# Layer 1 of a two-layer attention kernel ordered by pairs of row blocks instead of by groups of heads

**Profile.** How to read it: one execution, slowest core, us unless ns; L and a number is a source line. 1 busy time by engine, 2 the same in 40 slices (tenths; PEclk the granted TensorE clock), 3 DMA queues, 4 the chain that set the end, 5 groups by cost and what they waited for, 6 DMA issues and landing times.

```text
span 988.9 us, 18881 instructions; the slowest of 8 cores (980.2 to 988.9 us)
## 1 busy us (share of the span) xinstructions
PE 922.7 (93%) x7131; PEld 305.5 (31%) x7131; DVE 774.7 (78%) x1992; ACT 620.4 (63%) x822; POOL 314.3 (32%) x356
## 2 busy tenths in 40 slices
PE   1989999999999999999999999999999999999997
PEld 0223333333323333223333334433343222322322
DVE  4877788898868998678988667778798988688553
ACT  0167777788847888568877763245544555556675
POOL 5113345474633646445521212245510001011100
PEclk9669999999969999589999989999999999999998
DMA  5000023610000101001107022215555454563560
GB/s 144 0 1 2 2 35 62 154 31 18 16 17 12 28 21 13 12 29 38 22 15 168 1 74 59 72 43 121 121 122 122 122 122 122 121 142 86 119 150 8
DMA packets 27154, 63.51 MB, mean 64 GB/s; under 512 B 10344, under 2 KB 10692, under 8 KB 26904
## 3 DMA queue, kind: packets, MB, share of 16 engines
q1 hardware_dynamic: 19448, 54.11, 23.1%
q0 software_dynamic: 7616, 8.19, 4.0%
HBM read 60.37 MB, written 1.88 MB: 63 GB/s over the span
## 4 chain that ended last, share of the span: by engine, by line
PE 76%; DVE 14%; ACT 4%; issue 3%; DMA 1%; POOL 1%; SPq 0%; ACTq 0%; DVEq 0%; POOLq 0%
PE P L1089 21%; PE P L996 13%; PE P L1066 8%; DVE maxes L1514 6%; PE P L1113 6%; PE P L1008 6%; PE P L1044 4%; DVE junk L1537 3%; PE P L1173 3%; PE P L1082 3%; ACT probs L1347 2%; PE P L1049 2%; PE P L1015 2%; PE P L1150 1%; PE P L1205 1%
## 5 line engine op out<-in xcount | busy, mean ns | idle before, releaser
L1347 ACT ACTIVATE probs<-P 128x896 f32<-128x896 f32 (+1 forms) x560 | 479.3, 878 | 219.2 <-PE P L1066 128.3
L1514 DVE TENSOR_REDUCE maxes<-P 128x1 f32<-128x392 f32 (+1 forms) x800 | 402.2, 557 | 77.6 <-PE P L996 76.0
L1089 PE MATMUL P<-probs,vals 128*17 128x224 f32 (+2 forms) x3048 | 284.2, 446 | 0.2 <-ACT probs L1347 0.2
L1537 DVE CUSTOM_DVE_ANT_1 junk<-P,mstage 112x392 bf16<-112x392 f32 x448 | 232.1, 563 | 55.0 <-PE P L1008 49.3
L996 PE MATMUL P<-keys,q_stack 24*128 24x392 f16 (+1 forms) x800 | 192.5, 357 | 13.4 <-DVE maxes L1514 3.4
L996 PEld LDWEIGHTS P<-keys,q_stack 24*128 24x128 f16 (+1 forms) x800 | 57.6, 92 | 240.1 <-DVE maxes L1514 131.8
L1049 PE MATMUL P<-q_two,keys 25*128 25x448 f16 x672 | 128.7, 376 | 0.0
L1008 PE MATMUL P<-keys,q_stack 48*112 48x392 f16 x448 | 94.8, 372 | 11.7 <-DVE maxes L1537 9.1
L1066 PE MATMUL P<-bstage,flip 112*56 112x448 f16 (+1 forms) x616 | 94.6, 391 | 0.0
L830 POOL TENSOR_SCALAR high<-projected,marks 128x448 f16<-128x448 f32 (+1 forms) x33 | 45.5, 1379 | 130.8 <-ACT projected L1356 130.3
L1089 PEld LDWEIGHTS P<-probs,vals 128*17 128x17 f32 x3048 | 51.1, 96 | 92.9 <-issue 71.5
(11 more groups left out here) (155 smaller groups left out, 814.6 us busy)
## 6 DMA issues: line engine op xcount, KB each, us to landing
mstage<-t_bf SPq DMA_DIRECT2D x64, 343.0 KB
bstage<-t_hi SPq DMA_DIRECT2D x12, 514.5 KB
bstage<-t_lo SPq DMA_DIRECT2D x12, 514.5 KB
mstage<-t_back SPq DMA_DIRECT2D x8, 686.0 KB
lone<-t_lone SPq DMA_DIRECT2D x16, 257.2 KB
rwide<-d_rden POOLq DMA_DIRECT2D x12, 224.0 KB, 5.4
sums<-d_rden POOLq DMA_DIRECT2D x11, 224.0 KB, 5.3
wg<-in_wg POOLq DMA_DIRECT2D x6, 386.0 KB, 5.6
```

The lines of the kernel that those rows point to most:

```text
L1089: last = mm(P[32 * h:32 * h + HD + 1, PV, own], table[:, kt, h, :], probs[:, REAL[s] % 3, h, own], start=kt == 0 and part == 0, stop=kt == ...
L1347: A(probs[:, n % 3, 2 * p:2 * p + 2, 0:w], P[:, bank:bank + 2, 0:w], ACT.Exp).then_inc(exp_done, 1)
L1514: V.tensor_reduce(out=maxes0[0:size, unit.i % 2, t, HALVES[r], c:c + 1], in_=P[0:size, bank_of(job), 0:HALF], op=ALU.max, axis=AX.X).then_ ...
L1537: V.tensor_tensor_reduce(out=junk[:, PLAN.nth[job] % 3, 0:KC].rearrange("q (n a) -> q n a", n=W), in0=P[0:QT, bank_of(job), 0:KC].rearrang ...
```

**Old kernel.**

| | us |
|---|---|
| time, median of 3 runs | 993.19 (991.33 to 995.96) |
| span of the profiled execution, slowest core | 988.9 (cores 980.2 to 988.9) |
| PE busy | 922.7 (93%) |
| DVE busy | 774.7 (78%) |
| ACT busy | 620.4 (63%) |
| POOL busy | 314.3 (32%) |
| chain that ended last | PE 76%, DVE 14%, ACT 4%, issue 3% |

**Reference program.**

```python
# layer 1, x is (2, 128, 56, 56); 8 heads of 16, keys and values from the 3x3 stride-2 pooled x (784 tokens)
px = avg_pool_3x3_s2(x)
qt = conv1x1(x, w_qs, b_qs); kt = conv1x1(px, w_qs, b_qs); vt = conv1x1(px, w_vs, b_vs)
pi = softmax(mix_w @ mean(qt))                      # two mixtures of 8 channels for each head
attn = softmax(q @ k2 / temperature)                # for each (head, mixture)
out = sum over the mixtures of pi * (attn @ vt)
x = bn(conv1x1(out, w_out)) + x
# layer 2, 8 heads of 16, 3136 tokens
xn = (x - mean(x, axis=1)) / sqrt(var(x, axis=1) + eps) * gamma
q, k, v = split(w_qkv @ xn)
sim = q @ k * scale + bias                          # bias: a small network over relative positions
out = w_out @ (softmax(sim) @ v) + x
```

**Modification.** The 28 units of layer 1 go by pairs of row blocks outside, by groups of heads inside: blocks 0 and 1 for all four groups, then 2 and 3, 4 and 5, and 6 alone. The block of rows u is finished with unit `FINAL[u]` (6, 7, 14, 15, 22, 23, 27). Its layer norm and keys of layer 2 follow, and the first layer-2 unit's maxima are dealt to the steps as their keys come: those of quarters 0 and 1 and 2 within layer 1, those of quarter 3 in the bridge, which has 13 steps. All four groups' keys, values, weights and biases of layer 1 are kept at once (in what was the second buffer of layer 2's keys and values, and in `lone`, which is then cleared in the bridge); groups 1 to 3 are projected in steps -5 to 30. The output's `lnt` buffer is free for layer norm, so the output goes through `rwide`.

```diff
-DIRECT, STAGGER = 23, 4
+DIRECT, STAGGER = 22, 3
-LAST0 = FIRST1 - ROWS8
-BRIDGE = 16
+LAST0 = 22
+BRIDGE = 13
+ROW_PAIRS = ((0, 1), (2, 3), (4, 5), (6,))
+ORDER0 = [(g, u, GROUPS0 * n + g) for n, rows in enumerate(ROW_PAIRS) for g in range(GROUPS0) for u in rows]
+FINAL = [ORDER0.index(next(o for o in ORDER0 if o[0:2] == (GROUPS0 - 1, u))) for u in range(ROWS8)]
+ENTER = {1: (None, None, -5, -4, 1), 2: (-8, 1, 8, 10, 18), 3: (4, 9, 22, 24, 30)}
...
-            self.g, self.u = i // ROWS8, i % ROWS8
+            self.g, self.u, self.pair = ORDER0[i]
...
-    gap = 7 if i < LAST0 - 5 else 4 if i < LAST0 - 2 else 3
+    gap = 5 if i < LAST0 - 6 else 4 if i < LAST0 - 3 else 3
...
     def normed_at(self, n):
-        at = STAGES[LAST0 + n]["projected"] + 1 + self.lag(n)
+        at = STAGES[FINAL[n]]["projected"] + (4 if FINAL[n] < LAST0 else 1) + self.lag(n)
...
             if unit.i == FIRST1:
-                at = END0 - 9
-                steps = BASE[FIRST1] - 1 - at
-                for k, what in enumerate(unit.work):
-                    ready = self.keys_at(chunk_of(KROWS * (what[2] + 1) - 1)) + 2
-                    self.pairs[max(at + k * steps // len(unit.work), ready), "a"].append((unit, k, what))
+                ready = [self.keys_at(chunk_of(KROWS * (c + 1) - 1)) + 3 for c in range(CHUNKS)]
+                for j in range(QUARTERS):
+                    own = [(k, what) for k, what in enumerate(unit.work) if what[2] // 2 == j]
+                    at, end = ready[2 * j + 1], (ready[3], ready[5], END0, BASE[FIRST1] - 1)[j]
+                    for n, (k, what) in enumerate(own):
+                        self.pairs[at + n * (end - at) // len(own), "a"].append((unit, k, what))
...
         for group in range(1, GROUPS0):
-            at = BASE[first_of(group).i - 3]
-            put(at, "b", "k", group, 0, 0)
-            put(at + 2, "b", "k", group, 1, 0)
-            put(at + 4, "b", "v", group, 0)
+            put(ENTER[group][2], "b", "k", group, 0, 0)
+            put(ENTER[group][3], "b", "k", group, 1, 0)
+            put(ENTER[group][4], "b", "v", group, 0)
...
-        keys0 = [keys[1][:, 0, k * NP:(k + 1) * NP] for k in range(2)]
-        vals0 = [vals[1][:, 7 * k:7 * k + 7, :, :] for k in range(2)]
+        keys0 = [keys[1][:, 0, k * NP:(k + 1) * NP] for k in range(GROUPS0)]
+        vals0 = [vals[1][:, 7 * k:7 * k + 7, :, :] for k in range(GROUPS0)]
...
+                if s == END0 + 2:
+                    pool.wait_ge(pv_done, REAL[END0])
+                    G.memset(lone[:, :, :], 0.0).then_inc(lone_blank, 1)
...
             def take_output(job):
-                if j >= 2:
-                    act.wait_ge(added, j - 1)
-                A(lnt[:, j % 2, :], P[:, bank_of(job), 0:QB], ACT.Copy, scale=bar[:, B_GBN:B_GBN + 1]).then_inc(y_taken, 1)
+                A(rwide_of(j), P[:, bank_of(job), 0:QB], ACT.Copy, scale=bar[:, B_GBN:B_GBN + 1]).then_inc(y_taken, 1)
```

More of the change, by code:

```diff
@@ L38 @@
 BSLOTS, MSLOTS = 3, 6
+JUNK = 3
 KROWS = 7
@@ L76 @@
 AHEAD = 1
-SUMS0, RDEN = 6, 4
+SUMS0, RDEN = 5, 4
 EARLY_STACKS = 3
-DIRECT, STAGGER = 23, 4
+DIRECT, STAGGER = 22, 3
 GROUPS0, GROUPS1 = 4, 2
 FIRST1 = GROUPS0 * ROWS8
-LAST0 = FIRST1 - ROWS8
-BRIDGE = 16
+LAST0 = 22
[4 more added lines that the diff above has]
+ENTER = {1: (None, None, -5, -4, 1), 2: (-8, 1, 8, 10, 18), 3: (4, 9, 22, 24, 30)}
+ENTER1 = {GROUPS0: (26, 33), GROUPS0 + 1: (36, 43)}
+WEIGH = {0: 10, 1: 10, 2: 10, 3: 14}
 class Unit:
@@ L223, in stages @@
     freed = STAGES[-2] if i > 1 else before
-    follow("widened", max(at["stored_back"] + gap, freed.get("projected", 0)))
-    follow("multiplied", at["widened"] + gap - (3 if gap == 7 and UNITS[i].u % 2 else 0))
+    follow("widened", max(at["stored_back"] + gap, freed.get("projected", 0) + 1))
+    follow("multiplied", at["widened"] + gap)
     follow("projected", at["multiplied"] + 2)
@@ L439, in build @@
         wg = [sb(f"wg{k}", [128, WG]) for k in range(2)]
-        biases = [sb(f"biases{k}", [128, AW]) for k in range(2)]
-        quarter = [sb(f"quarter{k}", [128, 3]) for k in range(2)]
+        biases = [sb(f"biases{k}", [128, AW]) for k in range(GROUPS0 + GROUPS1)]
+        quarter = [sb(f"quarter{k}", [128, 3]) for k in range(GROUPS0)]
         marks = sb("marks", [128, 4])
@@ L450, in build @@
         probs = sb("probs", [128, 3, 4, QB])
-        junk = sb("junk", [QT, 3, QB], BF16)
+        junk = sb("junk", [QT, JUNK, KC], BF16)
         maxes0 = sb("maxes0", [QT0, 2, 4, 4, 2])
@@ L456, in build @@
         sums = [sb(f"sums{k}", [128, QB]) for k in range(2)]
-        den = sb("den", [QT, 2, 4, TILES])
-        rden = sb("rden", [QT, 2, 4, TILES])
-        wout = [sb(f"wout{k}", [128, 128]) for k in range(2)]
+        wout = [sb(f"wout{k}", [128, 128]) for k in range(GROUPS0)]
         rwide = sb("rwide", [128, QB])
[L462 to L465, removed]
         inverted = sb("inverted", [QT, TILES, 4])
@@ L473, in build @@
         P = ctx.enter_context(nc.psum_tensor("P", [128, 8, 512], F32))
+        first = lone[:, :, :].rearrange("p a n -> p (a n)")
+        narrow = [first[:, 256 * k:256 * k + 256].rearrange("p (a s j) -> p a s j", a=2, j=32) for k in range(GROUPS0)]
+        vals_rest = [first[0:4 * REST, 1024 + 128 * k:1152 + 128 * k].rearrange("p (h d) -> p h d", d=32) for k in range(GROUPS0)]
+        keys_rest = [first[:, 1536 + 32 * k:1568 + 32 * k].bitcast(F16).rearrange("p (h d) -> p h d", d=REST) for k in range(GROUPS0)]
+        tokens_rest = first[:, 1664:1728].rearrange("p (h d) -> p h d", d=REST)
+        biased_rest = first[0:4 * REST, 1728:1792].rearrange("p (h d) -> p h d", d=HD)
+        den, rden = (first[0:QT, at:at + 8 * TILES].rearrange("p (k s a) -> p k s a", k=2, a=TILES) for at in (1792, 1824))
         early = mstage[:, :, :, :].rearrange("p a s n -> p (a s n)").bitcast(F32)
@@ L481, in build @@
         posq = early[:, 4400:4400 + SPAN]
-        narrow = [early[:, 5000 + 256 * k:5256 + 256 * k].rearrange("p (a s j) -> p a s j", a=2, j=32) for k in range(2)]
         flat = bstage[:, :, :, :].rearrange("p b s n -> p (b s n)")
@@ L494, in build @@
         lots = flat[:, 3 * ROUNDS * TC:3 * ROUNDS * TC + 10 * 448].bitcast(F32).rearrange("p (a n) -> p a n", n=448)
-        early_sums = keys[1][:, :, :].rearrange("p a n -> p (a n)").bitcast(F32)[:, NP:NP + SUMS0 * QB]\
+        early_sums = keys[1][:, :, :].rearrange("p a n -> p (a n)").bitcast(F32)[:, 2 * NP:2 * NP + (SUMS0 - 1) * QB]\
             .rearrange("p (k n) -> p k n", n=QB)
@@ L500, in sums_of @@
         def sums_of(j):
-            return early_sums[:, j % SUMS0, :] if j < FIRST1 else sums[j % 2][:, :]
+            if j < FIRST1 and j % SUMS0 < SUMS0 - 1:
+                return early_sums[:, j % SUMS0, :]
+            return sums[0 if j < FIRST1 else j % 2][:, :]
         def rwide_of(j):
@@ L506, in rwide_free, with stack_slot @@
         def rwide_free(j):
-            return j - 1 if j < FIRST1 else j
-        keys0 = [keys[1][:, 0, k * NP:(k + 1) * NP] for k in range(2)]
-        vals0 = [vals[1][:, 7 * k:7 * k + 7, :, :] for k in range(2)]
+            n = j - 1 if j < FIRST1 else j
+            return (added if n <= LAST0 else yproj), n
+        def stack_slot(unit, p):
+            if unit.i == FIRST1:
+                return 4 + p
+            return 2 * (unit.i % 2) + p if unit.biased else unit.slot
+        keys0 = [keys[1][:, 0, k * NP:(k + 1) * NP] for k in range(GROUPS0)]
+        vals0 = [vals[1][:, 7 * k:7 * k + 7, :, :] for k in range(GROUPS0)]
         t_hi = nc.dram_tensor("t_hi", (8, QUARTERS, BLOCK), F16)
@@ L560, in build @@
         IN_RING = next(n for n, job in enumerate(PLAN.order) if job in PLAN.last_jobs)
-        IDLE0 = PLAN.last("qk", lambda j: j[1] < (FIRST1 if j[0] == "q" else GROUPS0))
+        POOLED_READ = PLAN.last("qk", lambda j: j[0] == "k" and j[1] < GROUPS0)
         def landed(j):
@@ L617, in between @@
         def between(job):
-            return job[0:2] in (("q", FIRST1), ("k", GROUPS0))
+            return job[0:2] == ("k", GROUPS0) and job[2] == ROWS8 - 1
         def is_biased(group):
@@ L637, in load_group @@
                 p, r = s // 2, s % 2
-                eng.dma_start(quarter[k][32 * s:32 * s + 24, :], packed[64 * r:64 * r + 24, BQ + p:BK + p + 1])\
+                eng.dma_start(quarter[group][32 * s:32 * s + 24, :], packed[64 * r:64 * r + 24, BQ + p:BK + p + 1])\
                     .then_inc(wg_loaded[k], 16)
@@ L715, in _ @@
                 stage_bias(b)
+            sp.wait_ge(pi_mm, 2)
+            sp.wait_ge(proj_made, POOLED_READ)
+            sp.wait_ge(vproj, PLAN.last("v", lambda j: j[1] < GROUPS0))
+            for b in range(2 * QUARTERS):
+                stage_max(b)
             sp.wait_ge(lone_blank, 1)
@@ L718, in _ @@
                 stage_lone(b)
-            sp.wait_ge(proj_made, IDLE0)
-            sp.wait_ge(vproj, PLAN.last("v", lambda j: j[1] < GROUPS0))
-            for b in range(2 * QUARTERS + MSLOTS):
```

(66 more changed lines are left out.)

34 lines of the change are left out of this document (16 added, 18 removed).

**Outcome.** The kernel now needs 4.8% more time.

The changed kernel takes 1052.06 us (median of 4 runs, 1038.23 to 1057.87) beside 994.58 us before (4 runs). The ratio, taken over the undisturbed runs alone (two of the four of the changed kernel), is 1.0479 with a 95% interval of 1.0412 to 1.0546: it is slower by about 48 us.

A forecast was written before the change was run, and what follows sets the result against it. TensorE was taken to bound layer 1, VectorE close behind, and a dependent chain paced by maxima the bridge. Terms -12.5 + 11 - 4 + 2 - 5, about -8, cautiously rounded to -6 us, gave 987 us, range 974 to 1001.

The forecast's parts named there:

- The bridge would go from 50.5 to 38 us: Between layers 1 and 2, from 600 to 650.5 us: about 31 maxima leave, 24 stay, saving 12.5 us.
- +11 us if TensorE remains the limit: Layer 1: 31 moved maxima cost TensorE 7 us and the projections of one block of rows about 4 us.
- Some 4 us come back: Layer 1, 540 to 580 us: crowded norm and maxima are thinned out, both engines have slack; 4 us returned.
- Earlier keys of groups 1 to 3: Start of the kernel: making these keys earlier costs perhaps 2 us.
- The shorter gaps of the denominators' round trip: Layer 1: shorter denominator gaps, together with a cleaner end of the layer, may give back 5 us.
- The rival: Layer 1: VectorE can't absorb 20 us of maxima, 24 us paid for 12.5 gained, about 1004 us; slower by over 0.5%: 0.23.

**Why the prediction was wrong.**

Predicted were 987 us and a faster kernel; measured were 1052 us, 4.8% slower (1.0412 to 1.0546).

The main cause, for about 26 of the 48 us: what follows a finished block of rows was moved from the end of layer 1 into the middle, units 8 to 23, where TensorE was already busy 263 of 270 us (core 7, before), and it cost more there than the end gave back. With the maxima put back to the end, units 8 to 23 of layer 1 took 20.7 us less. With the layer norm and keys of the first four blocks of rows put back as well, these units took another 19.6 us less. That is 40.3 us paid in the middle; on core 7, TensorE was busy 282.3 us there instead of 252.9. The end gained only 14.4 us by it: 145.9 us from unit 24 to layer 2, beside 160.3 us with all of it put back. The whole kernel went from a ratio of 1.0479 to 1.0219 with layer norm, keys, maxima and the loads of the maxima's bias windows all put back. The maxima alone broke even, 20.7 us against 19.0 at the end, and left the ratio at 1.0515; it was norm and keys, with the loads, that made the difference.

Two things stay open. The end gained so little with its clock low: TensorE ran at its lower level (1.2 of 2.4 GHz, "half clock") for 48 us in units 24 to 27, and for 9 us with everything put back. At the 0.36 us for each that is worked out below, these 39 us would be 14 us, so by this estimate half of what the end fails to return is the clock's. And the remaining 22 us (the ratio of 1.0219) stand with the new order of units, the early projections of groups 1 to 3, the shorter gaps and the buffers' new places, which no run took apart.

Point by point:

- The bridge would go from 50.5 to 38 us, 12.5 us less. This held: from the last step of layer 1 to the first exponential of layer 2 it is 41.7 us for 57.4, 15.7 us less. More left it than was counted, 38 of the first layer-2 unit's maxima and not about 31: 62 of them had stood between the last step of layer 1 and the first exponential of layer 2, and only 54 of these in the window from 600 us on in which the prediction counted.
- "On TensorE 31 x 0.23 us ... is 7 us, and the projections about 4 us: +11 us if TensorE remains the limit." **This is the step that failed.** Measured are the 40.3 us above. The step counted what had left the bridge, not what was added to the full stretch. Into units 8 to 23 went 40 maxima and the norm, keys and values of four blocks of rows. Of these maxima, 34 had stood in the last 30 us of layer 1 (core 7) and 6 in the bridge; the norm and keys had stood in units 24 to 27. The price of one maximum was too low as well: 20.7 us for 40 is 0.52 us, twice the 0.23 us taken from matmul busy time. On core 7, TensorE's busy time fell by 0.37 us for each; a maximum also takes VectorE's time and one of three banks in turn, and how the rest divides between them was not measured. A block of rows cost 4.9 us, close to the 4 us assumed, but there were four and not one.
- "Some 4 us come back", as the crowded stretch before the bridge is thinned out. It did not get thinner in time: from unit 24 to the last step it took 104 us for 95 (145.9 less 41.7, and 152.5 less 57.4). The clock is a likely part of this: 48 us at the lower level in units 24 to 27, 4 us before. Between cores of the same run, units 20 to 27 took 227.4 us with 41 us at half clock, and 249.5 us with 102 us: 0.36 us for each. By this slope, over units 20 to 27 (65 us at half clock, 8 before), the clock could account for up to 20 of the 48 us. That the low clock came with the early norm and keys is seen in their removal: with the maxima already back at the end, putting norm, keys and loads back too took it from 64 to 9 us there, and the end got 4.6 us shorter although it had more to do. The price is not settled: fillers that took the half clock from 48 to 15 us made the kernel slower (ratio 1.0658), as they cost TensorE time themselves. And the kernel before with no fillers had 52 us of it at the end, and lost 0.87%, net of the time that its fillers had taken.
- Earlier keys of groups 1 to 3 would cost 2 us. **This term was mis-sized as well.** Units 0 to 3 took 111.5 us for 92.8, and the first exponential came 3.2 us later: 22 us more, and much the same in every variant that kept the order. On core 7, TensorE was busy 103.5 us in these units for 89.0, with 28 more matmuls, and VectorE 71.0 for 70.2. Half clock there went from 19 to 42 us, which at 0.36 us for each would be 8 us. Some of it is work moved forward: with only the order, the shorter gaps, the early groups and the buffers' places left, units 8 to 19, which the groups' entries had left, took 13.6 us less than before the change. No run put the groups' entries or the order back, so the cause of the slow start stays open. So does what made units 24 to 27 with the bridge of that variant 7.8 us longer than before the change.
- The shorter gaps of the denominators' round trip would give back something. Instead units 4 to 7 took 9.5 us longer (runs of variants with the same loads: 4.5 us and more): the bias windows of the maxima were now loaded behind the other tables at about 200 us, and the small transfers waited behind them for up to 8.3 us. With the loads spread, these units took 70.1 us for 82.7, though the total didn't show it (1.0531, 1.0468 to 1.0593).
- The rival, slower because VectorE can't absorb the maxima (1004 us), had the right sign, and at most a part of the cause. With VectorE's part of 40 maxima cut from 0.56 to 0.2 us, units 8 to 23 won 6.3 us of the 20.7, and the total nothing; with these maxima gone from the middle altogether the total did not fall either.

On the clock, the Trainium skill, "TensorE: Matmul & The Clock Gate", section "HAM oscillation — how this bites in real kernels", puts the penalty at half of the time at the low clock. The runs here show less: 0.36 us for each between cores of one run in the full steps, and 0.1 us in the bridge, there net of the fillers that were taken out.

**What to carry to other kernels.**

Before work is moved out of a late, thinly filled stretch, price all of it in the stretch that receives it, at the receiver's full rate, and count what the giver returns from what ends last there: here 40 us were paid for 14, and the giver's clock was low for 39 us more afterwards. A side job's price beside a full engine can be well above its busy time there; for these maxima it was twice the matmul's busy time that had been counted. Bulk loads that move earlier need a look at which small transfers on the critical path share the DMA engines at that moment.

**What the runs showed of the hardware that was not expected.**

With the same program, cores of one run spent between 41 and 102 us of units 20 to 27 at half clock, and the stretch differed by 22 us; the slowest core, which sets the time, was the one with the most of it (core 3 of the changed kernel, core 7 with the loads spread, 102 us each). Where the clock was down, a group of eight value matmuls of 448 columns took 1.63 us in place of 0.88 (chain of waits of the kernel after, core 7):

```profile
570.44 0.88 PE P L1108 x8
...
608.87 1.63 PE P L1108 x8
```

A chain of short dependent links lost less: without its fillers the bridge ran at a clock of 0.64 on core 7 and took 62.6 us for 57.4.
